# Attention kernel: inverse sums multiplied into the exponentials ahead of their transposes, values in two banks

### What is the reference?

```python
h = _L0_tok_ref(...)
h = h + _L0_attn_ref(_layernorm(h), w_qkv, b_qkv, w_out, b_out)
h = h + _L0_ffn_ref(_layernorm(h), gate_w, base_w, base_b, lora_A, lora_B)
# in _L0_attn_ref
scores = jnp.einsum('bqhd,bkhd->bhqk', q, k) * scale + alibi
scores = jnp.where(causal, scores, -1e9)
attn = jax.nn.softmax(scores, axis=-1)
out = jnp.einsum('bhqk,bkhd->bqhd', attn, v).reshape(B, S, D)
```

### What does the change do?

The exponentials are multiplied in place, in SBUF, by the inverse of their sums (a 128x512 multiplication on VectorE for each sequence and round) and only then turned. The spread copies, the transposes of the inverse sums, their copy by ScalarE and the multiplication after the product are gone. The products with the values go to banks 6 and 7 in turn, so the next round's product no longer waits for the last one to be read. On VectorE the low part of the attended values moves ahead of the copies of the turned probabilities.

```diff
-    S_BANK, T_BANK, PV = (2, 3, 4, 5), (4, 5), 6
+    S_BANK, T_BANK, PV_BANK = (2, 3, 4, 5), (4, 5), (6, 7, 6, 7, 6, 7, 6, 6)
+    def attended(g):
+        return banks[:, PV_BANK[g], 0:TOK]
...
         def transposes(g, c):
             pe.wait_ge(scored, 2 * g + 2)
-            pe.wait_ge(exped, 2 * g + c + 1)
+            pe.wait_ge(normed, 2 * g + c + 1)
             for h in range(HG):
                 ins = nc.tensor.transpose(turned_probs(c, h), sc[c][:, h, :], M.ident[:, :])
             ins.then_inc(t_filled, 1)
-        def sums_turned(g, c):
-            pe.wait_ge(inverted, 2 * g + c + 1)
-            if g and c == 0:
-                pe.wait_ge(a_low, g)
-            nc.tensor.transpose(banks[:, PV, TOK + c * SEQ:TOK + (c + 1) * SEQ], rx[:, c, :, :]...)
...
         def weigh(g, c):
             pe.wait_ge(pt_ready, 2 * g + c + 1)
             if c == 0:
                 wait_left("VB.1" if g >= NG // 2 else "VA.1")
-                pe.wait_ge(r_out, g + 1)
+                if g >= 2:
+                    pe.wait_ge(a_low, g if g == NG - 1 else g - 1)
...
             if g + 1 < NG:
                 scores(g + 1)
-            sums_turned(g, 0)
-            sums_turned(g, 1)
             fill(third)
...
         def attended_high(g):
-            act.wait_ge(att_ready, g + 1)
-            nc.scalar.activation(M.AH[:, g, :], att, ACT.Identity, bias=bias(BV, g)).then_inc(a_high, 1)
+            act.wait_ge(pv_filled, 2 * g + 2)
+            nc.scalar.activation(M.AH[:, g, :], attended(g), ACT.Identity, bias=bias(BV, g)).then_inc(a_high, 1)
...
-            act.wait_ge(r_filled, 2 * g + 2)
-            if g:
-                act.wait_ge(att_ready, g)
-            nc.scalar.copy(rT[:, :], banks[:, PV, RT]).then_inc(r_out, 1)
...
-        def invert(g, c):
+        def normalise_probs(g, c):
             dve.wait_ge(exped, 2 * g + c + 1)
-            if g:
-                dve.wait_ge(r_filled, 2 * g + c - 1)
-            nc.vector.reciprocal(ri[:, c, :], sm[:, c, :]).then_inc(divided, 1)
-            dve.wait_ge(divided, 2 * g + c + 1)
-            nc.vector.tensor_copy(rx[:, c, :, :], spread(ri[:, c, :], 2, HD)).then_inc(inverted, 1)
+            nc.vector.reciprocal(ri[:, c, :], sm[:, c, :]).then_inc(inverted, 1)
+            dve.wait_ge(inverted, 2 * g + c + 1)
+            tt(sc[c][:, :, :], sc[c][:, :, :], spread(ri[:, c, :], 2, SEQ), ALU.mult).then_inc(normed, 1)
...
-            invert(g, 0)
-            invert(g, 1)
+            normalise_probs(g, 0)
+            normalise_probs(g, 1)
+            if g:
+                attended_low(g - 1)
             probs(g, 0)
             probs(g, 1)
-            if g:
-                attended_low(g - 1)
             if g + 1 < NG:
                 dve.wait_ge(nb_ready, g + 2)
                 score(g + 1, 0)
                 score(g + 1, 1)
-            dve.wait_ge(pv_filled, 2 * g + 2)
-            dve.wait_ge(r_out, g + 1)
-            if g:
-                dve.wait_ge(a_low, g)
-            tt(att, banks[:, PV, 0:TOK], rT[:, :], ALU.mult).then_inc(att_ready, 1)
```

More of the change, by code:

```diff
@@ L774, in attention_and_ffn @@
     sc, pt = [R(f"at_scores{c}", [P, HG, SEQ]) for c in range(CB)], [R(f"at_probsT{c}", [P, HG, SEQ]) for c in range(CB)]
-    rT = R("at_inverse_sumsT", [P, TOK])
     mn, sm, ri = R("at_minima", [P, CB, HG]), R("at_sums", [P, CB, HG]), R("at_inverse_sums", [P, CB, HG])
-    rx = R("at_inverse_sums_by_feature", [P, CB, HG, HD])
     iot, fence = R("at_iota", [P, SEQ], I32), R("at_fence", [P, 2 * NG + CB])
@@ L792, in attention_and_ffn @@
     stt, tt, ts = nc.vector.scalar_tensor_tensor, nc.vector.tensor_tensor, nc.vector.tensor_scalar
-    S_BANK, T_BANK, PV = (2, 3, 4, 5), (4, 5), 6
-    RT = slice(TOK, 2 * TOK)
+    S_BANK, T_BANK, PV_BANK = (2, 3, 4, 5), (4, 5), (6, 7, 6, 7, 6, 7, 6, 6)
     mv = banks[:, T_BANK[0], 0:2 * CB].rearrange("p (c k) -> p c k", c=CB)
     nwt = banks[:, T_BANK[0], 2 * CB:3 * CB]
-    att = banks[:, PV, RT]
     bias = lambda kind, g: M.bias[:, kind * DK + g:kind * DK + g + 1]
@@ L803, in attention_and_ffn @@
     s_filled, scored, exped = sem("s_filled"), sem("scored"), sem("exped")
-    divided, inverted = sem("divided"), sem("inverted")
-    t_filled, pt_ready, r_filled, r_out = sem("t_filled"), sem("pt_ready"), sem("r_filled"), sem("r_out")
-    pv_filled, att_ready, a_high, a_low = sem("pv_filled"), sem("att_ready"), sem("a_high"), sem("a_low")
+    inverted, normed = sem("inverted"), sem("normed")
+    t_filled, pt_ready = sem("t_filled"), sem("pt_ready")
+    pv_filled, a_high, a_low = sem("pv_filled"), sem("a_high"), sem("a_low")
     nb_ready, pool_chain, h_ready = sem("nb_ready"), sem("pool_chain"), sem("h_ready")
@@ L990, in transposes @@
             ins.then_inc(t_filled, 1)
-        def sums_turned(g, c):
-            pe.wait_ge(inverted, 2 * g + c + 1)
-            if g and c == 0:
-                pe.wait_ge(a_low, g)
-            nc.tensor.transpose(banks[:, PV, TOK + c * SEQ:TOK + (c + 1) * SEQ], rx[:, c, :, :].rearrange("p h d -> p (h d)"), M.ident[:, :])\
-                .then_inc(r_filled, 1)
         def weigh(g, c):
@@ L1003, in weigh @@
                 wait_left("VB.1" if g >= NG // 2 else "VA.1")
-                pe.wait_ge(r_out, g + 1)
+                if g >= 2:
+                    pe.wait_ge(a_low, g if g == NG - 1 else g - 1)
             for h in range(HG):
                 rows = slice(h * HD, (h + 1) * HD)
-                ins = nc.tensor.matmul(banks[rows, PV, tok(c)], vn[:, c, g * P + h * HD:g * P + (h + 1) * HD], pt[c][:, h, :],
+                ins = nc.tensor.matmul(attended(g)[rows, tok(c)], vn[:, c, g * P + h * HD:g * P + (h + 1) * HD], pt[c][:, h, :],
                                        start=True, stop=True, tile_position=(0, h * HD))
@@ L1014, in project_out @@
                 pe.wait_ge(a_low, d + 1)
+                if d == 0 and c == 1:
+                    pe.wait_ge(a_low, NG - 2)
                 if d == 0 and c == 0:
@@ L1298, in attended_low @@
             dve.wait_ge(a_high, g + 1)
-            stt(M.AL[:, g, :], att, bias(BV, g), M.AH[:, g, :].bitcast(F32), ALU.add, ALU.subtract).then_inc(a_low, 1)
+            stt(M.AL[:, g, :], attended(g), bias(BV, g), M.AH[:, g, :].bitcast(F32), ALU.add, ALU.subtract).then_inc(a_low, 1)
         weight_low_dve(nc, dve, M, S, 4)
```

### Where does the old version spend its time?

How to read it: one execution, slowest core, us unless ns; L and a number is a source line. 1 busy time by engine, 2 the same in 40 slices (tenths; PEclk the granted TensorE clock), 3 DMA queues, 4 the chain that set the end, 5 groups by cost and what they waited for, 6 DMA issues and landing times. The chain is left out here.

```text
span 219.6 us, 4148 instructions; the slowest of 8 cores (217.6 to 219.6 us)
## 1 busy us (share of the span) xinstructions
PE 186.1 (85%) x1457; PEld 156.9 (71%) x1457; DVE 141.3 (64%) x442; ACT 140.6 (64%) x349; POOL 148.2 (67%) x124
## 2 busy tenths in 40 slices
PE   0099630567999999999999999989989999999995
PEld 0033110557989888998898889979967788888894
DVE  4999899799659678015526677577577163881611
ACT  2299995799788763546578958958958906750000
POOL 2000079999999999995736997997997984651000
PEclk9999796585699999999999999999999999999999
DMA  5970041000039505460089970740584005000202
GB/s 127 310 248 1 0 145 46 0 3 0 3 113 279 184 1 191 128 258 1 3 245 292 310 301 4 215 170 1 187 229 168 3 0 191 0 3 0 78 21 96
DMA packets 4628, 25.02 MB, mean 114 GB/s; under 512 B 640, under 2 KB 1024, under 8 KB 2048
## 3 DMA queue, kind: packets, MB, share of 16 engines
q1 hardware_dynamic: 4608, 24.76, 34.4%
HBM read 23.71 MB, written 1.05 MB: 113 GB/s over the span
## 5 line engine op out<-in xcount | busy, mean ns | idle before, releaser
L181 POOL TENSOR_TENSOR w_low<-w_raw,w_high 128x512 fp32r<-128x512 f32 x72 | 97.5, 1393 | 16.2 <-ACT w_high L166 16.2
L372 POOL TENSOR_TENSOR s_w<-s_g,s_e 128x512 f32<-128x512 f32 x16 | 21.7, 1382 | 26.1 <-ACT s_e L606 26.1
L166 ACT CAST w_high<-w_raw 128x2048 fp32r<-128x2048 f32 x19 | 36.0, 1903 | 0.0
L961 PE MATMUL banks<-x_high,w_low 128*128 128x256 f32 x128 | 33.0, 294 | 0.0
L961 PE MATMUL banks<-x_high,w_high 128*128 128x256 f32 x128 | 31.5, 282 | 0.0
L1174 ACT ACTIVATE at_scores<-at_scores,at_minima 128x128 f32<-128x128 f32 x64 | 24.8, 390 | 6.3 <-DVE at_minima L1277 6.3
L724 PE MATMUL banks<-s_w,s_v 128*64 128x64 f32 x256 | 16.5, 303 | 12.9 <-DVE s_v L545 10.2
L724 PEld LDWEIGHTS banks<-s_w,s_v 128*64 128x64 f32 x256 | 15.5, 210 | 14.6 <-DVE s_v L545 11.2
L961 PEld LDWEIGHTS banks<-x_high,w_low 128*128 128x128 f32 x128 | 24.3, 190 | 1.4 <-issue 1.2
L961 PEld LDWEIGHTS banks<-x_high,w_high 128*128 128x128 f32 x128 | 24.4, 191 | 0.1
L694 PE MATMUL banks<-mean_w 128*128 128x512 f32 x16 | 10.1, 799 | 11.4 <-DVE s_r L427 11.4
(11 more groups left out here) (213 smaller groups left out, 430.4 us busy)
## 6 DMA issues: line engine op xcount, KB each, us to landing
w_raw<-weights SPq DMA_DIRECT2D x20, 1024.0 KB, 7.9
out<-ff_result SPq DMA_DIRECT2D x3, 256.0 KB, 2.1
ff_lora_a_gate<-la_gate SPq DMA_DIRECT2D x1, 544.0 KB, 7.6
at_out_b<-out_b SPq DMA_DIRECT2D x1, 512.0 KB, 3.7
ff_base_b<-base_b SPq DMA_DIRECT2D x1, 512.0 KB, 4.7
ff_lora_b<-lora_bt SPq DMA_DIRECT2D x1, 512.0 KB, 8.3
s_pack<-pack SPq DMA_DIRECT2D x1, 448.0 KB, 5.4
out<-ff_result SPq DMA_DIRECT2D x2, 128.0 KB, 1.7
```

The source lines that it names most:

```text
L166: nc.scalar.copy(M.high[k][:, :], M.raw[k][:, :]).then_inc(S.w_high, 1)
L181: ins = nc.gpsimd.tensor_tensor(out=M.low[k][:, piece], in0=M.raw[k][:, piece], in1=M.high[k][:, piece].bitcast(F32), op=ALU.subtract)
L372: ins = ptt(out=w[k % NW][:, :, :, :], in0=spread(G[:, :, chunk(k)].rearrange("p c s -> p s c"), 3, NA), in1=spread(E[:, :, chunk(k)].rear ...
L961: ins = nc.tensor.matmul(*operands, start=(m == 0), stop=(m == ALL3 - 1))
```

### How long did it take before?

| what | value |
|---|---|
| time, median of 3 runs | 221.28 us (221.04 to 221.47) |
| span of the profiled execution | 219.6 us |
| busy share PE / DVE / ACT / POOL | 85% / 64% / 64% / 67% |
| attention rounds in that span | about 104 to 174 us |
| transposes of exponentials (L989) | 64 matmuls, 273 ns median |
| copies of spread inverse sums (L1288) | 16, 610 ns mean |

### Did it help?

New time over old: 1.0361, so slower.

The kernel became slower: 228.74 us (228.64 to 228.83) against 221.16 us before, timed beside it; the ratio is 1.0361, 95% interval 1.0329 to 1.0393. I had forecast 224.0 us.

The account below looks back on a forecast made before the run. A loop through GpSimd, not TensorE, was taken to set the rounds' pace. 221.3 + 2.85 (GpSimd held up) + 0.7 (transposes' wait) - 0.8 (removed transposes) gave about 224.0 us, range 221.4 to 225.6.

Parts of the forecast that it names:

- A loop through GpSimd: In the rounds: position bias, exponentials, ScalarE cast and weight subtractions take 17.56 us per two rounds; removed work would not shrink it.
- -0.8 us for the removed transposes: First and last rounds: transposes taken off TensorE there would save about 0.8 us.
- Each product costs GpSimd some 0.48 us: Each new 128x512 VectorE product delays GpSimd 0.48 us, half of 0.96; two per long stretch, about +0.95 us per two rounds.
- three long stretches of GpSimd: GpSimd's subtractions ahead of the scores of rounds 3, 5 and 7 would be lengthened, +2.85 us.
- The transposes' wait for reciprocal and product: About 0.6 us plus a wait for GpSimd's piece; hidden where bias comes last, about +0.7 us in first and last rounds.
- The strongest way to the other side: Products do not hold up GpSimd or fall into its idle time; removed transposes show at the ends: 220.5 us; faster, chance 0.14.

### Why was the prediction wrong?

The main cause of the slowdown: the new 128x512 product on VectorE reads two SBUF tensors, GpSimd's subtractions and that product shut each other out, and TensorE's transposes now wait for the blocked product. With the inverse sums moved to PSUM, so that the product reads one SBUF tensor, the kernel took 221.74 us instead of 228.74, with the same instructions in the same order and 16 products of 686 to 689 ns instead of 691 to 1645. About a third of the 7.6 us lost came by way of TensorE's clock, which fell behind these waits. (The attention goes through eight rounds, 0 to 7, and the scores of a round need GpSimd's position bias for it.)

- **A loop through GpSimd sets the pace of the rounds before, and the work taken away is not in it: right.** With no product at all the kernel took 219.82 us, 0.6% below before, and two rounds 17.42 us instead of 17.55. The forecast gave -0.8 us for the removed transposes; the removed work was worth 1.3, some 0.9 of it behind the last scores.
- **Each product costs GpSimd some 0.48 us, and three long stretches of GpSimd bring +2.85 us: right in kind, a little too large.** The instruction that gave the price, called a product in the forecast, was a subtraction, but one that reads two SBUF tensors too. The stretch of eight subtractions went from 10.04 to 10.87 us, 0.42 us for each of two products. With the product kept but nothing waiting for it, rounds 3 and 4 took 18.29 us instead of 17.55, rounds 5 and 6 the same, and round 2 took 10.76 instead of 9.89, so the three stretches brought 2.35 us, and the whole kernel took 222.15 us, as the removed work gave some back.
- **The transposes' wait for reciprocal and product is hidden wherever the position bias comes last, shows in the first and last rounds and adds only about 0.7 us: this step failed.** The 0.7 is too little by the forecast's own price, 0.6 us or more in each of two rounds. On the one core whose TensorE kept its clock, the first round grew by 0.94 us and the stretch from the scores of round 7 to the end by 1.06 us, 2.0 together, where the forecast's +0.7 and -0.8 made -0.1. Between them the wait was not hidden either where the clock fell: I judged "comes last" by the trace of before and did not carry the delay on. In round 3 both products met a subtraction of GpSimd and took 1.38 and 1.50 us on the slowest core. TensorE waited 1.76 and 1.05 us, and only then did the second transposes, twelve key products and the next scores. The scores of round 4 came so late (139.83 us) that the bias of round 5, ready at 147.77, was no longer the last: its scores started at 149.09. On a core of middling speed rounds 3 and 4 went from 17.55 to 19.81 us. On the core that kept its clock they took 18.32, no more than with nothing waiting for the product (18.29), but rounds 5 and 6 took 18.99. Letting the transposes go without the product took 6.6 us off.
- **A fall of TensorE's clock was no term of the sum.** In the rounds of the kernel before, the clock stood at its full level on every core. After the change it fell to its lower level for some microseconds, behind the waits of round 3 on seven of the eight cores of the profiled execution, and in the last round on three. These three are the slowest (225.2, 226.3 and 226.9 us; the others 223.7 to 224.4). Two cores show what that costs: both began the second transposes of the last round at the same time (172.50 and 172.53 us); one kept its clock there and ended at 223.7 us, the other, which had waited 1.97 us for the first product instead of 0.73, had a granted clock of 0.62 and 0.70 in the two stretches of 5 us behind 170 us and ended at 226.3. The slowest core sets the time. With needless matmuls in the waits of two rounds, TensorE kept its clock on every core, and the kernel took 226.28 us: about 2.5 of the 7.6 us lost. The core that kept its clock without them agrees: from its first scores to its end it took 4.9 us more than before. So the forecast's 224.0 lacked, by an estimate from this core and that run, some 2.1 us for the first and last rounds and 2.5 for the clock.
- **The strongest way to the other side, that the products run beside GpSimd without holding it up, at 220.5 us:** they do hold it up. Without that blocking the time is that of before (ratio 1.0007, 0.9978 to 1.0036): the 1.3 us that the removed work is worth are used up by what the transposes still wait in the first and the last round, about 0.95 us each beside the kernel with no product; rounds 1 to 6 lost nothing to the wait, though TensorE waited 0.34 and 0.91 us in round 3.

The Trainium skill says on its page "SBUF — State Buffer", section "SBUF: two separate sides", that VectorE and GpSimd share a pair of ports that is an exclusive lock, taken by a VectorE instruction with two SBUF inputs against a GpSimd one that reads SBUF, for the whole instruction. The traces agree: 1.06 us for an average product with two SBUF inputs, 0.69 for one with a PSUM input.

What stays open: beyond the clock's share the runs do not split the 7.6 us into a sum. Blocking, wait and clock act on one another: with the blocking taken away the kernel came back to the time of before, and with the wait taken away to 0.7% above it. Nor do they show why one core of eight kept its clock behind the same waits.

### What carries over to other kernels?

A VectorE operation with two SBUF tensors beside a busy GpSimd has no fixed price: here the same product took 0.69 to 1.65 us, and what waits for it pays the longer one. Where one operand is small, try it in PSUM, or put the operation where nothing waits for it. Before a wait is called hidden, follow it one round on: what TensorE does behind the wait, and at which clock, decides whether the old last comer is still the last.

### What was not expected of the hardware?

TensorE's clock fell though it had not stood still for long at a time: in the 4 us ahead it was busy 1.19 us, with four transposes between waits of 1.76 and 1.05 us, and the next 4 us had a granted clock of 0.57, at 1.2 GHz for most of them. The kernel with sums in PSUM had waits of 0.34 and 0.91 us in the same place and kept 2.4 GHz there. Equal waits did not bring equal falls: in round 3 two cores waited 1.77 and 1.05, and 1.76 and 1.05 us, and from 135 to 140 us the one had a mean granted clock of 0.73, the other of 0.50. A third waited 1.76 and 1.06 us, was busy 1.19 us in the same 4 us as the slowest core, and kept 1.00. The Trainium skill says on its page "TensorE: Matmul & The Clock Gate", section "What's actually happening", that a monitor sets the clock by how busy the array has been of late; the runs agree as far as needless matmuls in the waits kept the clock at 1.00 on all eight cores.

The cost to the two blocked engines was uneven: on the slowest core a product with a subtraction in its way took up to 0.95 us longer, while GpSimd lost about 0.42 us to each product.
